# Attention of a six-block kernel: spread keys, 32-row by 64-query energy tiles, four energy banks, mask product in 64-row tiles

### Which function is being tuned?

```python
# per batch: 64 queries, 128 keys, D = 128; HEADS = 16, HEAD_DIM = 8
v = einsum('nlhd,df->nlhf', v, values_weight)
k = einsum('nlhd,df->nlhf', k, keys_weight)
q = einsum('nqhd,df->nqhf', q, queries_weight)
energy = einsum('nqhd,nkhd->nhqk', q, k)
energy = where(mask == 0, -1e+20, energy)
attn = softmax(energy / sqrt(EMBED_SIZE), axis=3)
out = einsum('nhql,nlhd->nqhd', attn, v).reshape(n, q_len, EMBED_SIZE)
return einsum('nqd,df->nqf', out, fc_weight)
```

### What does the change do?

- The keys are spread instead of the queries: `kd` holds four copies of the context, each zeroed but for every fourth head's rows. VectorE writes them in the stage before the last one, one copy at each of its last four experts. The spreading of the queries, and the zeroing of `qd`, are gone.
- A unit is now two batches by four heads. The energies of two units are made together: two mask products of 64 rows by 512 columns on the two row halves of TensorE, and four f32 products of a 32-row strip by 64 queries, each with 512 columns of keys.
- Four banks hold energies, and four buffers the exponentials, instead of two each. The other banks are dealt out anew; first and second half no longer share one for queries and output.
- The low part of the expert weights (`w1_lo`) is made by GpSimd in the stage before the last one.
- The scheduler gets other lengths, a drain time for each engine, and other dependences; the very last answer goes to two banks, one for each tile.

The core of the diff (the lengths of the tasks outside attention, the waits and banks of the state-space block, and the last answer's two banks are left out):

```diff
-        self.qd = sb("qd", [P, B, HEADS, S])
+        self.kd = sb("kd", [P, B, UP, KV])
+        self.w1_lo = sb("w1_lo", [P, E1, I1], F32R)
...
-        self.ident_b = sb("ident_b", [P, P], BF16)
+        self.ident_b = sb("ident_b", [P, 2, S], BF16)
...
-            def round_weights(experts):
+            def split_weights(experts):
 
                 for e in experts:
-                    nc.gpsimd.tensor_copy(chip.w1_hi[:, e, :], chip.w1[:, e, :])
+                    steps.done(nc.gpsimd.tensor_copy(chip.w1_hi[:, e, :], chip.w1[:, e, :]))
+                    nc.gpsimd.tensor_tensor(chip.w1_lo[:, e, :], chip.w1[:, e, :], chip.w1_hi[:, e, :].bitcast(F32), ALU.subtract)
...
+            def spread_keys(j):
+
+                nc.vector.tensor_scalar(chip.kd[:, :, j, :], chip.ctx_t[:].rearrange("p (b k) -> p b k", k=KV),
+                                        chip.own4[:, j:j + 1], None, ALU.mult)
+
             def prepare_heads():
 
+                for g in range(2):
+                    half = slice(S * g, S * g + S)
+                    nc.vector.tensor_copy(chip.ident_b[half, :, :], chip.ident[half, half].unsqueeze(1).broadcast_to([S, 2, S]))
+                steps.done(nc.vector.tensor_reduce(chip.own4[:], chip.own[:].rearrange("p (r j) -> p j r", j=UP), AX_X, ALU.add))
...
+                elif e >= E0 - UP:
+                    spread_keys(e - (E0 - UP))
...
-        add("spread_a", u, "ACT", 2.9, ("q_copy", u))
-        add("spread_d", u, "DVE", 2.9, ("q_copy", u))
...
-        add("energy", k, "PE", 1.1, ("spread_a", u), ("spread_d", u), before("prob", 2))
-        add("top", k, "DVE", 0.8, ("energy", k))
-        add("prob", k, "ACT", 1.0, ("top", k), before("probT", 2))
-        add("probT", k, "PE", 0.43, ("prob", k), before("probT_copy", 1))
-        add("probT_copy", k, "ACT" if k % 2 else "DVE", 0.55, ("probT", k), before("attend", 2))
-        add("attend", k, "PE", 1.1, ("probT_copy", k), before("attend", 1), ("rows", t - 1) if k % TPU == 0 and t else None)
-        if k % TPU == TPU - 1:
+        if k % 2 == 0:
+            add("energy", s, "PE", 1.6, ("q_copy", u), before("prob", 4), before("prob", 3))
+        add("top", k, "DVE", 0.7, ("energy", s), before("top", 1))
+        add("prob", k, "ACT", 1.15, ("top", k), before("prob", 1), before("probT", 4))
+        add("probT", k, "PE", 0.45, ("prob", k), before("probT_copy", 1))
+        add("probT_copy", k, "ACT" if k % 2 else "DVE", 0.6, ("probT", k), before("attend", 2))
+        add("attend", k, "PE", 0.82, ("probT_copy", k), before("attend", 1), ("rows", t - 1) if k % GROUPS == 0 and t else None)
...
-        bank_e, bank_t, bank_o, bank_s = bk[0:2], bk[2], bk[3], bk[4]
-        bank_h, bank_y, bank_r = bk[0:2], bk[2:4], bk[4]
-        bank_xd, bank_pc, bank_go = bk[5], bk[6], bk[7]
+        bank_e, bank_t, bank_o = bk[0:4], bk[4], bk[5]
+        bank_d = bk[6:8]
+        bank_z = [bk[6], bk[4]]
+        bank_xe, bank_xd, bank_gc = [bk[6], bk[4]], bk[7], bk[6]
+        bank_h, bank_y, bank_r, bank_last = bk[0:2], bk[2:4], bk[5], bk[6]
+        by_batch = lambda bank: bank[:].rearrange("p (j g q) -> p g j q", g=2, q=S)
         pair = lambda bank: bank[:].rearrange("p (c n) -> p c n", c=2)
...
                 elif what == "energy":
-                    b, g = k // 2, k % 2
-                    if k % HU == 0:
-                        for spread in (qd_act, qd_dve):
-                            pe.wait_ge(spread[k // HU], 1)
+                    t, groups = k // 2, (2 * (k % 2), 2 * (k % 2) + 1)
+                    pe.wait_ge(q_sb[t // TPH], 1)
                     if k >= 2:
-                        pe.wait_ge(prob_ready, k - 1)
-                    e = bank_e[k % 2]
-                    nc.tensor.matmul(e[:], chip.ident_b[:], chip.mask_add[:].rearrange("p i k -> p (i k)"),
-                                     start=True, stop=False, skip_group_check=True)
-                    for i in range(UP):
-                        h0 = 2 * (UP * g + i)
-                        last = nc.tensor.matmul(e[:, i * KV:(i + 1) * KV], chip.qd[:, b, h0:h0 + 2, :].rearrange("p h q -> p (h q)"),
-                                                chip.ctx_t[:, b * KV:(b + 1) * KV], start=False, stop=(i == UP - 1),
-                                                skip_group_check=True)
+                        pe.wait_ge(prob_ready, 2 * (k - 1))
+                    for r in groups:
+                        half = slice(S * (r % 2), S * (r % 2) + S)
+                        nc.tensor.matmul(bank_e[r][:], chip.ident_b[half, :, :].rearrange("p g q -> p (g q)"),
+                                         chip.mask_add[half, :, :].rearrange("p j k -> p (j k)"),
+                                         start=True, stop=False, skip_group_check=True)
+                    for g in range(2):
+                        for r in groups:
+                            b, strip = 2 * t + g, slice(32 * r, 32 * r + 32)
+                            last = nc.tensor.matmul(bank_e[r][S * g:S * g + S, :], qT[strip, b // HB, (b % HB) * S:(b % HB + 1) * S],
+                                                    chip.kd[strip, b, :, :].rearrange("p j k -> p (j k)"), start=False, stop=(g == 1),
+                                                    skip_group_check=True)
                     last.then_inc(energy, 1)
...
                 elif what == "attend":
-                    b, g, t = k // 2, k % 2, k // TPU
+                    t, r = k // GROUPS, k % GROUPS
                     if k % 2:
                         pe.wait_ge(probT_sa, k // 2 + 1)
                     else:
                         pe.wait_ge(probT_sb, k // 2 + 1)
-                    if k % TPU == 0 and t:
+                    if r == 0 and t:
                         pe.wait_ge(z_ready, t)
-                    for i in range(UP):
-                        cols = (b % 2) * PAIRS * 2 * VW + (UP * g + i) * 2 * VW
-                        h0 = 2 * (UP * g + i)
-                        last = nc.tensor.matmul(bank_o[:, cols:cols + 2 * VW], probT[:, k % 2, i * P:(i + 1) * P],
-                                                chip.v[:, b, h0:h0 + 2, :].rearrange("p h f -> p (h f)"), start=True, stop=True)
+                    for g in range(2):
+                        for p in range(UP // 2):
+                            cols = (g * PAIRS + r * UP // 2 + p) * 2 * VW
+                            h0 = UP * r + 2 * p
+                            last = nc.tensor.matmul(bank_o[:, cols:cols + 2 * VW], probT[:, k % 2, g, 2 * p:2 * p + 2, :].rearrange("p j q -> p (j q)"),
+                                                    chip.v[:, 2 * t + g, h0:h0 + 2, :].rearrange("p h f -> p (h f)"), start=True, stop=True)
                     last.then_inc(o_ps, 1)
                 elif what == "z":
...
-        def spread_heads(engine, heads, u, done):
-
-            for h0 in heads:
-                rows = slice(32 * (h0 // 4), 32 * (h0 // 4) + 32)
-                to = chip.qd[rows, HB * u:HB * u + HB, h0, :]
-                of = qT[rows, u, :].rearrange("p (b q) -> p b q", q=S)
-                if engine is nc.scalar:
-                    last = engine.activation(to, of, ACT.Identity, scale=chip.own[rows, h0:h0 + 1])
-                else:
-                    last = engine.tensor_scalar(to, of, chip.own[rows, h0:h0 + 1], None, ALU.mult)
-            last.then_inc(done, 1)
...
                 elif what == "prob":
                     act.wait_ge(negtop_ready, k + 1)
-                    if k >= 2:
-                        act.wait_ge(probT_ps, k - 1)
+                    if k >= 4:
+                        act.wait_ge(probT_ps, k - 3)
                     for i in range(UP):
-                        last = nc.scalar.activation(prob[:, k % 2, i, :], bank_e[k % 2][:, i * KV:(i + 1) * KV], ACT.Exp,
+                        last = nc.scalar.activation(prob[:, k % 4, i, :], bank_e[k % 4][:, i * KV:(i + 1) * KV], ACT.Exp,
...
```

More of the change, by code:

```diff
@@ L37 @@
 E0, CAP, I0 = 8, S // 8 * 2, 512
-HEADS, HD = 16, 8
+HEADS, HD, UP = 16, 8, 4
 CH, SN = 256, 16
@@ L508, in recurrence_order @@
     add("fold_w", 0, 0, "PE", 0.9, ("gate1", 2, 0))
-    for k in range(B + 2):
-        add("zero", 0, k, "POOL", 0.95, ("ix", 0, 0), ("zero", 0, k - 1) if k else None)
-    filler = ("fold_w", "zero")
+    for k in range(HALVES):
+        add("ones", 0, k, "POOL", 0.95, ("ix", 0, 0), ("ones", 0, k - 1) if k else None)
+    filler = ("fold_w", "ones")
     return schedule(tasks, lambda n: -100.0 if n[0] in filler else 6 * (STREAMS - n[2]), 0.2, 0.02)
@@ L955, in _ @@
             pool.wait_ge(chip.ffn1_in, 32)
-            round_weights(range(E1))
+            split_weights(range(E1))
         @block.vector
@@ L1059, in plan @@
             after[other].append(name)
+    whole = {name: length + DRAIN[engine] for name, (engine, length, _) in tasks.items()}
     way = {}
@@ L1063, in way_of @@
         if name not in way:
```

(124 more changed lines are left out.)

88 lines of the change are left out of this document (34 added, 54 removed).

### What does the profiler show before the change?

How to read it: one execution, slowest core, us unless ns; L and a number is a source line. 1 busy time by engine, 2 the same in 40 slices (tenths; PEclk the granted TensorE clock), 3 DMA queues, 4 the chain that set the end, 5 groups by cost and what they waited for, 6 DMA issues and landing times.

```text
span 266.4 us, 3727 instructions; the slowest of 8 cores (260.1 to 266.4 us)
## 1 busy us (share of the span) xinstructions
PE 197.7 (74%) x1270; PEld 171.4 (64%) x1276; DVE 136.5 (51%) x417; ACT 125.3 (47%) x327; POOL 48.6 (18%) x102
## 2 busy tenths in 40 slices
PE   6562527574534699982479999969449999999993
PEld 6240313242214599981469999968439999999993
DVE  1347497869454425225472437683654836464321
ACT  1341644859404023332586446752128845666550
POOL 2403193203030520003029200100220002000000
PEclk9986555557555569998586899997957999999998
DMA  6999999000000000000000000000000000000000
GB/s 142 280 332 328 331 326 331 18 0 0 0 0 0 0 4 0 2 0 0 0 0 4 0 0 2 0 1 2 0 0 0 2 1 2 0 14 10 0 2 20
DMA packets 2920, 14.36 MB, mean 54 GB/s; under 512 B 324, under 2 KB 1622, under 8 KB 2134
## 3 DMA queue, kind: packets, MB, share of 16 engines
q1 hardware_dynamic: 2342, 13.26, 15.3%
q10 hardware_dynamic: 560, 0.87, 1.4%
HBM read 13.86 MB, written 0.26 MB: 53 GB/s over the span
## 4 chain that ended last, share of the span: by engine, by line
PE 41%; DVE 5%; ACT 5%; issue 2%; POOL 0%; DVEq 0%; ACTq 0%; POOLq 0%
PE d_bk L1440 11%; PE d_bk L1318 5%; PE d_bk L1343 4%; PE d_bk L1382 3%; PE d_bk L1425 3%; PE d_bk L1427 3%; PE d_bk L1426 3%; PE d_bk L1330 3%; ACT c_qd L1451 2%; ACT d_prob L1479 1%; PE d_bk L1372 1%; DVE d_xc L1641 1%; PE d_bk L1293 1%; PE d_bk L1314 1%; PE d_bk L1305 1%
## 5 line engine op out<-in xcount | busy, mean ns | idle before, releaser
L1542 ACT ACTIVATE d_h<-d_bk,c_w 128x256 f32<-128x256 f32 x64 | 25.1, 476 | 17.2 <-PE d_bk L1427 17.2
L1440 PE MATMUL d_bk<-c_w,d_h 128*128 128x128 f32 x256 | 30.9, 275 | 0.0
L1440 PEld LDWEIGHTS d_bk<-c_w,d_h 128*128 128x128 f32 x256 | 29.7, 192 | 0.2 <-ACT d_h L1542 0.2
L1318 PE MATMUL d_bk<-c_ctx_t,c_qd 128*128 128x128 f32 x128 | 19.9, 307 | 3.8 <-ACT c_qd L1451 3.1
L1479 ACT ACTIVATE d_prob<-d_bk,d_negtop 128x128 f32<-128x128 f32 x64 | 18.1, 375 | 9.0 <-DVE d_negtop L1612 5.8
L1425 PE MATMUL d_bk<-d_fT_hi,c_w_hi 128*128 128x256 f32 x64 | 20.4, 318 | 0.4 <-ACT d_h L1542 0.4
L1318 PEld LDWEIGHTS d_bk<-c_ctx_t,c_qd 128*128 128x128 f32 x128 | 19.8, 222 | 1.0 <-issue 0.2
L1612 DVE TENSOR_REDUCE d_negtop<-d_bk 128x4 f32<-128x512 f32 x16 | 11.0, 690 | 17.6 <-PE d_bk L1318 17.4
L1427 PE MATMUL d_bk<-d_fT_hi,d_w_lo 128*128 128x256 f32 x64 | 18.5, 288 | 0.0
L1426 PE MATMUL d_bk<-d_fT_lo,c_w_hi 128*128 128x256 f32 x64 | 18.4, 288 | 0.0
L1713 DVE SCALAR_TENSOR_TENSOR c_x<-d_bk,d_comb,c_x 128x128 f32<-128x128 f32 x32 | 9.7, 346 | 16.9 <-PE d_bk L1440 16.9
(11 more groups left out here) (273 smaller groups left out, 438.0 us busy)
## 6 DMA issues: line engine op xcount, KB each, us to landing
c_w<-ffn_w SPq DMA_DIRECT2D x2, 2048.0 KB, 22.1
c_gate<-ffn_gate SPq DMA_DIRECT2D x1, 2048.0 KB, 31.1
c_up<-ffn_up SPq DMA_DIRECT2D x1, 2048.0 KB, 36.5
c_down<-ffn_down SPq DMA_DIRECT2D x1, 2048.0 KB, 41.2
c_w<-pack SPq DMA_DIRECT2D x1, 1224.0 KB, 14.3
c_w<-pack ACTq DMA_DIRECT2D x1, 594.0 KB, 9.8
c_ctx_t<-ctxT SPq DMA_DIRECT2D x2, 256.0 KB, 7.6
c_ctx_n<-ctx SPq DMA_DIRECT2D x1, 512.0 KB, 11.0
```

The costliest lines, as they stand in the source:

```text
L1318: last = nc.tensor.matmul(e[:, i * KV:(i + 1) * KV], chip.qd[:, b, h0:h0 + 2, :].rearrange("p h q -> p (h q)"), chip.ctx_t[:, b * KV:(b + ...
L1440: last = nc.tensor.matmul(bank_y[i % 2][:, t * D:(t + 1) * D], h[:, i % 2, m, t * P:(t + 1) * P], chip.w2[:, e * M + m, :], start=(m == 0) ...
L1542: nc.scalar.activation(h[:, i % 2, m, :], pair(bank_h[m // 2])[:, m % 2, :], ACT.Gelu, bias=chip.weight("b1")[:, e * M + m:e * M + m + 1]) ...
```

### What were the times without the change?

| what | value |
|---|---|
| median of 3 runs | 269.34 us (268.9, 269.34, 271.2) |
| profiled execution, span of the slowest core (core 0) | 266.4 us |
| spans of the 8 cores | 260.1 to 266.4 us |
| TensorE matmul busy over the span | 197.7 us (74%) |
| VectorE / ScalarE / GpSimd busy | 136.5 us (51%) / 125.3 us (47%) / 48.6 us (18%) |
| energy products (L1318) busy | 19.9 us, 128 instructions for 64 products |
| exponentials (L1479) busy | 18.1 us |
| last stage | from about 121.5 us to the end |

### Faster or slower?

Run time went up by 4.9%.

The changed kernel takes 281.47 us (median of 5 runs, 281.32 to 283.0); the kernel before 269.19 us (268.53 to 271.2). The ratio is 1.049 (95% interval 1.045 to 1.053): slower by 5%, where 254 us was forecast.

What follows compares the result with a forecast made beforehand. TensorE was taken as the bound from about 126 us, apart from two kinds of gap; 5 us for spreads, 6 for energies and 4 for idle time sum to 15 us, from 269.3 to 254 us, range 246 to 263.

Steps and rivals of the forecast that it cites:

- All four at once: Attention energies of two units: four tiles together take 0.9 us plus 0.2 to 0.4 us of masks, against 2.2 us.
- the tiles run at once: Energy products on different TensorE strips: all four together save 8 us over eight pairs of units; two at once, nothing.
- shorter energies: Energies and masks in the attention: about 1.0 us saved per pair of units, 8 us, of which 6 counted.
- the spreads: Spreading of the queries at the last stage's start: removing both and the gap ahead saves 6.4 us, 5 counted.
- the idle time: TensorE's wait ahead of the expert products: four banks end the first half's attention sooner, closing 4 us.
- The rival: Attention's 32-row tiles run one after another, 14 us more, less 6 us, with lower clock: 278 us; slower chance 0.06.
- the copies of the keys: Four key copies of about 1 us each on VectorE, lying beside TensorE's expert products.
- the weight split: Second weight part moves into GpSimd's idle time, at no price.

### Why was the prediction wrong?

The forecast was 254 us, from 269, with 6% for a slower kernel; measured were 281.5 us against 269.2, ratio 1.049 (1.045 to 1.053).

**The main cause** is TensorE's granted clock. From about 126 to 190 us, nearly all of the attention, it stayed at 0.5, that is 1.2 GHz, though TensorE was busy almost without a gap (on the slowest core 5.95 of 6 us or more, and 9.65 of 10 or more, in every stretch); in the kernel before it was at 2.4 GHz for nearly all of 150 to 180 us. What holds it down is that each energy product now fills 32 of 128 rows, and four side by side half of the array. With 64 rows in each tile, in place of 32, the same four products side by side, in the same time at full clock, had the kernel take 259.0 us, ratio to the kernel before 0.970 (0.963 to 0.977); with whole-array products of the same length it was 257.35 (one execution). At full clock two units' worth of attention cost 0.32 + 1.02 + 2 x (0.59 + 0.80) = 4.1 us, at half clock 7.46; over the 8 pairs of units that is 27 us, and in the changed kernel's own executions the five core spans whose mean clock was about 0.81 (250.5 to 252.4 us) lie about that far below the other 35 (0.70 to 0.73, 275.6 to 281.3 us). Those five also show that the half-filled array does not always lose the clock, only mostly.

**The step that failed** is the pricing of every term at the full clock of the kernel before ("All four at once would be 0.9 us plus 0.2 to 0.4 us of masks"). The figures for the mask and the energies of a unit (0.22 and 0.89 us) came from a stretch at 1.00, and the prediction took that clock as given for other work, in all of its terms. What the runs showed in its place is a clock of 0.50 for some 60 us, which costs the 27 us above. The trace of before showed both levels in the attention (mean 0.60 at 144 to 150 us, 1.00 later), so the clock could not be taken as given. The page "TensorE: Matmul & The Clock Gate" of the Trainium skill, in its Part 1, says that a gate sets the clock by how busy the engine has been. The traces agree only in part: at 6.00 of 6.00 us busy the clock was 0.50 with 32-row tiles and 1.00 with 64-row tiles (132 to 138 us), so how much of the array was filled counted too.

**Right: the tiles run at once.** The prediction counted 6 us for shorter energies, 8 if all four tiles ran at once. Four products of 512 columns took 1.02 us at full clock; one after another they would take four times the 0.89 us that the same count of columns took before (four products of 128), 3.6 us. The energies and masks of two units went from 2.2 to 1.34 us, 0.88 us less, or 7 us in 8 pairs. The transposes right behind the tiles took 0.59 us in place of 0.44, which leaves about 6. This saving is real only at full clock, which the changed kernel did not get. With whole-array energies of the short length, going back to the old length cost 7.8 us (257.35 to 265.1 us). The Trainium skill's same page, Part 3, gives a speedup of 3.07 for four row tiles of 32 rows and 512 columns; here it is 3.6 / 1.02 = 3.5 for a two-by-two set.

**Partly right: the spreads and the idle time.** 5 us were counted for the spreading of the queries, which is gone, and 4 for idle time ahead of the experts that would close. The first energies did start 3.9 us earlier (126.7 against 130.6 us), 0.9 of it since the stage itself began earlier. But with eight whole-array energy products for two units, as many as before, and all the rest of the change in place, the kernel took 265.1 us against 268.1: that rest, the tiled mask included, is worth only 3 us. In the run with 64-row tiles the first expert product started at 192.7 us, 7.9 us earlier than before, and the time was 8.9 us less, not 15: at 160 to 190 us TensorE is not full (7.29 of 10 us at 180), and its clock is 0.50 to 0.78 up to 200. The chain of waits there goes through the state-space block and the router, and TensorE sat idle for 3.4 us just ahead of the experts, waiting for VectorE's expert shares. The idle time moved; it did not close. So even at full clock the 15 us were 4 to 6 too many, which alone would have left the time within 246 to 263 us.

**Wrong mechanism for the other side.** The rival said 278 us, by tiles that run one after another (14 us) plus a lower clock "on narrow tiles". That the time came out close is luck: the tiles did not run one after another, and the lower clock did it alone. In the rival's sum 269.3 + 14 - 6 is already 277, which leaves the clock under 1 us, where it cost some 27. With this mechanism named and left without a price of its own, the chance of 0.06 for a slower kernel had nothing under it.

**Right: the copies of the keys and the weight split** cost nothing that shows: the four copies took 0.75 us each beside TensorE's products (9.05 of 10 us busy at 104 to 114 us), and the last stage began 0.9 us earlier than before.

Open: whether a tile that is too small can be filled up with zeros, that is 64-row tiles whose second strip has zero weights, so that they compute what the 32-row ones do, was not tried. The kernel before points that way, without showing it: its energy products had weights that were zero outside each head's 8 rows, and the clock rose to 1.00 in its attention. Why a single core sometimes gets the clock and its neighbour does not was not tested either.

### What carries over to other kernels?

A product moved from the whole array to small tiles can be faster in cycles and slower in time: read the granted clock of the stretch, and of every core, before pricing a term at full clock. Compare the new form with a whole-array product of the same length, whatever it computes; if the clock rises with that one, the fill is the first suspect, and a half-way form (here 64 rows) tests it. With eight cores and the slowest one as the metric, a mix that gets the clock on seven of them has gained nothing.

### What did the runs show of the hardware?

- Full busy time at half clock: some 60 us at 0.50 with TensorE busy at least 9.65 of 10 us on the slowest core. With tiles of 32 rows by 64 columns, four at once, 35 of 40 core spans were 275.6 us or more; with 64 by 64 none of 32 was above 258.3.
- Once up, the clock outlasts such work: after a start at full clock it held at 1.00 through 24 us of 32-row attention on all eight cores of the profiled execution, the fastest of six, and then fell on three within the next 10 us.
- VectorE can be held up by GpSimd's two-input operations. With the weight split moved beside it, a VectorE operation on 128 x 1 elements took 1120 ns on average, against 215 before, and the mask's operation of 128 x 128 elements 1120 against 220. In the timeline (start, us, engine)

```profile
100.85 1.27 POOL L949 TENSOR_TENSOR c_w_lo<-c_w,c_w_hi 128x512 fp32r<-128x512 f32 x1
101.19 0.94 DVE L1027 SCALAR_TENSOR_TENSOR c_tap_bias<-c_w 128x1 f32<-128x1 f32 x1
```

the 0.94 us operation ends at 102.13 us, with GpSimd's at 102.12 (start plus length). The Trainium skill's page "SBUF — State Buffer", in its section on the two separate sides, describes a port pair that the two engines share and that one of them holds for a whole instruction; these two ends agree with it. The last stage began no later for it (its first product at 123.3 us on the slowest core, 124.2 before).
